# Groups of 896 instead of 512 edges in the first edge stage, and the zeroing of the second table moved within the dense stage

### What does this kernel compute?

```python
agg = jax.ops.segment_sum(x[src], dst, num_segments=N)     # dst sorted, N = 100000
z = (1.0 + eps_gin) * x + agg                              # N x 256
t = relu(batchnorm(z @ W1 + b1, g1, bt1))                  # N x 512
u = relu(batchnorm(t @ W2 + b2 + x, g2, bt2))              # N x 256
y = layernorm(x + u)
support = y @ W.T
out = layernorm(y + segment_sum(edge_weight[:, None] * support[dst], src, N))
```

### Which lines change?

In the first stage a group has 7 x 128 = 896 edges instead of 4 x 128: 28 groups instead of 49, with 196 gathers and 196 adds in both. There are two buffers for gathered rows instead of four, and 11 own buffers for the sums instead of 24, with four more in the memory of `xb`, used once each, after which the loads of `xb` follow. `comb` is one PSUM tile, computed and evicted in two halves, and ScalarE instead of VectorE spreads the keys. In the dense stage the seven zero stores that the loop leaves over stand in the first four steps of the ring instead of at the end.

```diff
@@ -19,9 +19,11 @@
 EG = 8
 EBUF = 6
 URING = 6
-KA = 4
-AROWS = 4
-ASUMS = 24
+KA = 7
+KA1 = 4
+AROWS = 2
+AOWN = 11
+ALENT = 4
 ASEL = 2
 
 
@@ -38,7 +40,7 @@
         s.C = -(-e // (128 * KA)) * KA
         s.NG = s.C // K
         s.NA = s.C // KA
-        assert s.NA * KA == s.C and s.NA > ASUMS + AROWS
+        assert s.NA * KA == s.C and s.NA > AOWN + ALENT + AROWS
         assert s.NG >= -(-s.NB // 2)
         s.ZR = 8
         s.NZ = -(-(n + 1 + KA * 128) // (128 * s.ZR))
@@ -145,7 +147,8 @@
         sbase = sb("sbase", [128, C], f32)
         picked = [sb(f"picked{s}", [128, K], i32) for s in range(ERING)]
         epsc = sb("epsc", [128, 1], f32)
-        upto = [sb(f"upto{k}", [128, (k + 1) * 128], f32) for k in range(KA)]
+        upto_all = sb("upto", [128, KA * 128], f32)
+        upto = [upto_all[:, (KA - 1 - k) * 128:KA * 128] for k in range(KA)]
         spare = sb("spare", [128, KA], f32)
         spare_i = sb("spare_i", [128, KA], i32)
 
@@ -157,23 +160,32 @@
 
 
         next_ph = ExitStack()
-        xb = [sb(f"xb{s}", [128, G, D], f32, next_ph) for s in range(XPRE)]
+        xlent = sb("xb", [128, XPRE * G * D], f32, next_ph)
+        xb = [xlent[:, s * G * D:(s + 1) * G * D].rearrange("p (g d) -> p g d", g=G) for s in range(XPRE)]
         x_loaded = [sem(f"x_loaded{s}") for s in range(XPRE)]
         ph = ExitStack()
         w2f = sb("w2f", [128, KH, D], f32, ph)
         lwf = sb("lwf", [128, KD, D], f32, ph)
         rows_x = [sb(f"rows_x{s}", [128, KA, D], f32, ph) for s in range(AROWS)]
-        sums = [sb(f"sums{s}", [128, KA, D], f32, ph) for s in range(ASUMS)]
+        sums = [sb(f"sums{s}", [128, KA, D], f32, ph) for s in range(AOWN)]
+        sums += [xlent[:, s * KA * D:(s + 1) * KA * D].rearrange("p (k d) -> p k d", k=KA) for s in range(ALENT)]
         sel = [[sb(f"sel{s}_{k}", [128, (k + 1) * 128], f32, ph) for k in range(KA)] for s in range(ASEL)]
         diag = sb("diag", [128, KA, 128], f32, ph)
         cnt = sb("cnt", [128, C], f32, ph)
         ddiff = sb("ddiff", [128, C], f32, ph)
         dbase = sb("dbase", [128, C], f32, ph)
-        keyrow = [ps(f"keyrow{s}", 512, ph) for s in range(2)]
-        comb = [ps(f"comb{s}", KA * D, ph) for s in range(2)]
-        lwp = ps("lwp", 512, ph)
-
-
+        keyrow = [ps(f"keyrow{s}", 1024, ph) for s in range(2)]
+        comb = ps("comb", KA * D, ph)
+
+        def sums_slot(g):
+
+            return g if g < AOWN + ALENT else (g - AOWN - ALENT) % AOWN
+
+        def sums_last(g):
+
+            return g - AOWN - ALENT if g < 2 * AOWN + ALENT else g - AOWN
+
+        HALVES = ((0, KA1), (KA1, KA))
 
         pool_passed, dve_passed = sem("pool_passed"), sem("dve_passed")
         const_loaded = sem("const_loaded")
@@ -212,7 +224,7 @@
         def select_chunk(k, key, row, to, count):
 
             return nc.vector.scalar_tensor_tensor(out=to[:, 0:(k + 1) * 128], in0=row[:, 0:(k + 1) * 128], scalar=key,
-                                                  in1=upto[k][:, :], op0=ALU.is_equal, op1=ALU.mult, accum_out=count)
+                                                  in1=upto[k], op0=ALU.is_equal, op1=ALU.mult, accum_out=count)
 
         with ph, nc.Block() as block:
             @block.sync
@@ -231,8 +243,8 @@
                 over(sp, 0, sh.NZ, RING, zero)
                 sp.wait_ge(table_zeroed, 16 * sh.NZ)
                 for s in range(XPRE):
-                    sp.wait_ge(sums_ready, NA - 2 * XPRE + 2 * s)
-                    sp.dma_start(xb[s][:, :, :].rearrange("p g d -> p (g d)"), block_of(xv, s, 128)).then_inc(x_loaded[s], 16)
+                    sp.wait_ge(sums_added, (AOWN + ALENT + 2 + s) * (16 * KA))
+                    sp.dma_start(xb[s].rearrange("p g d -> p (g d)"), block_of(xv, s, 128)).then_inc(x_loaded[s], 16)
 
             @block.scalar
             def _(act):
@@ -246,48 +258,64 @@
                 for j, v in enumerate((b2, g2, bt2)):
                     act.dma_start(rows2[:, j, :], v.rearrange("(a n) -> a n", a=1).to_broadcast([128, D])).then_inc(const_loaded, 16)
 
+                def spread_keys(g):
+
+                    after(act, keyrow_ready, g)
+                    for k in range(KA):
+                        c = g * KA + k
+                        last = nc.scalar.activation(diag[:, k, :], ident[:, :], ACT.Identity, scale=kdst[:, c:c + 1])
+                    last.then_inc(keys_spread, 1)
+
+                def evacuate(g, half):
+                    lo, hi = HALVES[half]
+                    act.wait_ge(comb_ready, 2 * g + half + 1)
+                    if half == 0 and sums_last(g) >= 0:
+                        act.wait_ge(sums_added, (sums_last(g) + 1) * (16 * KA))
+                    nc.scalar.copy(sums[sums_slot(g)][:, lo:hi, :],
+                                   comb[:, lo * D:hi * D].rearrange("p (k d) -> p k d", k=hi - lo)).then_inc(sums_ready, 1)
+
+                act.wait_ge(pool_consts, 3)
+                act.wait_ge(dve_c, 1)
+                spread_keys(0)
                 for g in range(NA):
-                    act.wait_ge(comb_ready, g + 1)
-                    after(act, sums_added, (g - ASUMS + 1) * (16 * KA))
-                    nc.scalar.copy(sums[g % ASUMS][:, :, :],
-                                   comb[g % 2][:, :].rearrange("p (k d) -> p k d", k=KA)).then_inc(sums_ready, 1)
+                    if g < NA - 1:
+                        spread_keys(g + 1)
+                    evacuate(g, 0)
+                    evacuate(g, 1)
 
             @block.gpsimd
             def _(pool):
                 nc.gpsimd.memset(ident[:, :], 0.0).then_inc(pool_consts, 1)
                 nc.gpsimd.memset(ones[:, :], 1.0)
-                for k in range(KA):
-                    made = nc.gpsimd.memset(upto[k][:, :], 1.0)
-                made.then_inc(pool_consts, 1)
+                nc.gpsimd.memset(upto_all[:, :], 1.0).then_inc(pool_consts, 1)
                 pool.wait_ge(pool_consts, 2)
                 nc.gpsimd.affine_select(out=ident[:, :], in_=ident[:, :], compare_op=ALU.not_equal, fill=1.0,
                                         base=0, pattern=[[-1, 128]], channel_multiplier=1)
-                for k in range(KA):
-                    own = upto[k][:, k * 128:(k + 1) * 128]
-                    nc.gpsimd.affine_select(out=own, in_=own, compare_op=ALU.is_ge, fill=0.0,
-                                            base=0, pattern=[[-1, 128]], channel_multiplier=1)
+                own = upto_all[:, (KA - 1) * 128:KA * 128]
+                nc.gpsimd.affine_select(out=own, in_=own, compare_op=ALU.is_ge, fill=0.0,
+                                        base=0, pattern=[[-1, 128]], channel_multiplier=1)
                 nc.gpsimd.iota(spare_i[:, :], pattern=[[128, KA]], base=N + 1, channel_multiplier=1).then_inc(pool_consts, 1)
                 pool.wait_ge(idx_loaded, 16 * 2 * LOADS)
 
                 def gather(c):
                     g, k = c // KA, c % KA
-                    after(pool, comb_ready, g - AROWS + 1)
+                    after(pool, comb_ready, 2 * (g - AROWS + 1))
                     pool.sem_inc(pool_passed, 1)
                     pool.indirect_dma_start(rows_x[g % AROWS][:, k, :], None, x,
                                             IOA(ap=gsrc[:, c:c + 1], axis=0)).then_inc(x_gathered[g % AROWS], 16)
 
                 def add(g):
-                    pool.wait_ge(sums_ready, g + 1)
+                    pool.wait_ge(sums_ready, 2 * g + 2)
                     pool.wait_ge(cnt_ready, g + 1)
                     pool.wait_ge(table_zeroed, 16 * sh.NZ)
                     after(pool, sums_added, g * (16 * KA))
                     pool.sem_inc(pool_passed, 1)
                     for k in range(KA):
                         c = g * KA + k
-                        pool.indirect_dma_start(agg, IOA(ap=tdst[:, c:c + 1], axis=0), sums[g % ASUMS][:, k, :], None,
+                        pool.indirect_dma_start(agg, IOA(ap=tdst[:, c:c + 1], axis=0), sums[sums_slot(g)][:, k, :], None,
                                                 compute_op=ALU.add).then_inc(sums_added, 16)
 
-                early = (ASUMS + AROWS) * KA
+                early = (AOWN + ALENT + AROWS) * KA
                 for c in range(early):
                     gather(c)
                 c = early
...
@@ -343,9 +366,7 @@
                 def group(g):
 
                     dve.wait_ge(keyrow_ready, g + 1)
-                    if g < NA - 1:
-                        spread_keys(g + 1)
-                    after(dve, comb_ready, g - ASEL + 1)
+                    after(dve, comb_ready, 2 * (g - ASEL + 1))
                     for k in range(KA):
                         c = g * KA + k
                         last = select_chunk(k, kdst[:, c:c + 1], keyrow[g % 2], sel[g % ASEL][k], cnt[:, c:c + 1])
@@ -355,8 +376,6 @@
                             aim2(g - 1)
                     last.then_inc(sel_ready, 1)
 
-                dve.wait_ge(dve_c, 1)
-                spread_keys(0)
```

(29 more changed lines are left out.)

### What did one profiled run look like?

The page is one execution under the profiler, slowest core; times in us unless marked ns, Lnnn a source line. Parts: engine busy times, 40 slices in busy tenths (PEclk is TensorE's granted clock), DMA queues, the critical chain, the costliest instruction groups (busy, mean ns, idle before and its releaser), DMA issues. The chain is left out here.

```text
span 5377.6 us, 84319 instructions
## 1 busy us (share of the span) xinstructions
PE 4010.2 (75%) x26830; PEld 2976.2 (55%) x26830; DVE 3798.5 (71%) x6291; ACT 3021.6 (56%) x5248; POOL 2525.8 (47%) x1586
## 2 busy tenths in 40 slices
PE   8133327887999999999999999976766555555553
PEld 6122224444677777777777777755655555455553
DVE  4111108998677777777777777766655489999998
ACT  1000003443566666666666666644443389999999
POOL 7167770000566666666666666657777600000000
PEclk9666669999999999999999999988888777777776
DMA  9955559997455555555555555546666589999997
GB/s 397 425 133 86 85 75 370 410 410 309 169 211 211 211 208 207 208 207 210 209 207 207 207 207 207 209 173 118 118 131 154 120 316 393 397 394 396 398 394 268
DMA packets 342642, 1312.66 MB, mean 244 GB/s; under 512 B 46066, under 2 KB 98034, under 8 KB 267194
## 3 DMA queue, kind: packets, MB, share of 16 engines
q1 hardware_dynamic: 198358, 873.99, 42.6%
q0 software_dynamic: 98752, 230.92, 18.5%
q10 hardware_dynamic: 45428, 206.53, 9.5%
HBM read 821.77 MB, written 489.49 MB: 244 GB/s over the span
## 5 line engine op out<-in xcount | busy, mean ns | idle before, releaser
L779 DVE TENSOR_TENSOR tl<-tf,th 128x512 f16<-128x512 f32 (+1 forms) x784 | 1053.8, 1399 | 267.6 <-ACT th L734 267.6
L824 POOL TENSOR_TENSOR usum<-usum,ub 128x1024 f32<-128x1024 f32 x196 | 643.7, 3284 | 668.3 <-DVE ub L792 668.2
L705 PE MATMUL pc<-w2h,th 128*128 128x256 f16 x3136 | 854.8, 273 | 1.4 <-DVE ub L792 1.4
L707 PE MATMUL pc<-w2h,tl 128*128 128x256 f16 x3136 | 854.8, 273 | 0.0
L706 PE MATMUL pc<-w2l,th 128*128 128x256 f16 x3136 | 854.8, 273 | 0.0
L1250 PE MATMUL wr<-ident,wt 128*128 128x128 f32 x1568 | 316.5, 368 | 440.7 <-ACT wt L1274 440.6
L746 ACT ACTIVATE sq<-ub 128x1024 f32<-128x1024 f32 x196 | 207.2, 1057 | 777.2 <-DVE ub L792 777.2
L731 ACT ACTIVATE tf<-pt,bias,scale 128x512 f32<-128x512 f32 (+1 forms) x784 | 612.8, 782 | 9.8 <-PE pt L695 9.7
L734 ACT ACTIVATE th<-pt,bias,scale 128x512 f16<-128x512 f32 (+1 forms) x784 | 617.2, 787 | 0.0
L397 PE MATMUL comb<-rows_x,sel 128*128 128x256 f32 x980 | 278.9, 451 | 445.7 <-DMA rows_x<-in_x,gsrc 288.0
L827 POOL TENSOR_TENSOR qsum<-qsum,sq 128x1024 f32<-128x1024 f32 x196 | 548.4, 2798 | 0.0
(11 more groups left out here) (181 smaller groups left out, 9652.1 us busy)
## 6 DMA issues: line engine op xcount, KB each, us to landing
agg<-zrows SPq DMA_DIRECT2D x198, 1024.0 KB, 12.1
xb<-in_x SPq DMA_DIRECT2D x195, 512.0 KB, 9.5
ab<-agg SPq DMA_DIRECT2D x195, 512.0 KB, 8.8
xc<-in_x SPq DMA_DIRECT2D x195, 512.0 KB, 4.8
ac<-agg SPq DMA_DIRECT2D x195, 512.0 KB, 5.7
ubuf<-ub ACTq DMA_DIRECT2D x195, 512.0 KB, 5.0
un<-ubuf SPq DMA_DIRECT2D x97, 1024.0 KB, 9.3
xn<-in_x SPq DMA_DIRECT2D x97, 1024.0 KB, 7.4
```

Source lines behind the costliest of these rows:

```text
L705: nc.tensor.matmul(o, th[s][:, k, c], w2h[:, k, :], start=(k == 0), stop=False)
L707: last = nc.tensor.matmul(o, tl[s][:, k, c], w2h[:, k, :], start=False, stop=(k == KH - 1))
L779: nc.vector.tensor_tensor(tl[s][:, m, 0:n], tf[:, m, 0:n], th[s][:, m, 0:n], ALU.subtract).then_inc(tl_ready, 1)
L824: nc.gpsimd.tensor_tensor(usum[0:P], usum[0:P], ub[s][0:P], ALU.add).then_inc(usum_done, 1)
```

### How long did it take before?

| | us |
|---|---|
| time, median of 3 (range) | 5387.19 (5386.38 to 5387.28) |
| the profiled execution's own time | 5379.26 |
| its span in the trace | 5377.6 |
| busy: PE / PEld / DVE / ACT / POOL | 4010.2 / 2976.2 / 3798.5 / 3021.6 / 2525.8 |
| zero stores of the second table | 99, from 1459.1 to 3576.4 |

### What happened to the run time?

Run time went down by 0.79%.

| | before | after |
|---|---|---|
| time, median (range) | 5387.12 us (5386.38 to 5387.28) | 5347.93 us (5341.73 to 5348.31) |
| ratio after / before, 95% interval | | 0.9921 [0.9909, 0.9934] |
| span of the trace | 5377.6 us | 5346.5 us |

The account below looks back on a forecast made before the run. GpSimd was taken to bound the edge stage once the table is zeroed, and late zero stores the dense stage's end. Edge stage -14, dense end -11, extra bytes +1 give -24 us: 5363 us, range 5348 to 5380.

Parts of the forecast that it names:

- That GpSimd sets the edge stage's end once the table is zeroed: Edge stage: GpSimd's stretch from first scatter-add at 299.69 us to about 808.4, 509 us long, sets the end.
- the 196 adds keep their price: Edge stage: 196 scatters at 1.57 us each, 0.30 between two, stay at 367 us.
- The waits between groups: Edge stage: boundaries fall from 48 to 27; last ones without gathers, about 3.4 us each, fall from three to one.
- nearly hidden: Edge stage: where two gathers lie between groups, the landing of the old adds hardly shows.
- irregular waits: Edge stage: small irregular waits, fewer with fewer groups, put at 6 us saved.
- The gathers: nine us less between the adds: Edge stage: 77 instead of 84 gathers left after the zeroing, at 1.0 + 0.3 us: 9 us less.
- The last group's longer matmuls: Edge stage's last group: matmuls grow from 10 to 28, about 20 us; last add waits roughly 8 us more.
- That TensorE finishes the first 16 groups by 240 us: Edge stage: first 16 groups, 12.5 us of matmuls and 2 of the rest each, take an estimated 240 us.
- its way to the other side: Edge stage: two row buffers delay TensorE past 300 us, late adds slip 40 us, time 5403 us; slower 0.05.
- The dense stage's end: 11 us gained, with 3 us for the change of stage: Dense stage's end: moving seven zero stores removes GpSimd's 14.79 us idle, block's change still about 3 us: 11 us saved.
- the stores cost nothing in the early steps: Dense stage: stores move to early steps, which are TensorE's; more bytes there and among the gathers may return 1 us.

### Why was the prediction right in direction and too small?

The forecast was 5363 us, a gain of 24; measured were 5347.93 us and a gain of 39.2. The main cause of the measured gain is in the first edge stage: GpSimd stops less often, and for less time, between two groups of scatter-adds for those of the earlier group to land. Groups of 896 edges have 27 such boundaries instead of 48, and have three gathers in 25 of them, which fill the 3.2 us from the end of a group's last add's issue until the next add can be issued. The waits, counted beyond the 0.30 us that stand before every issue, fell from 30.6 to 6.1 us, and the stage's adds, from the first to the last, from 508.7 to 471.7 us. With groups of 512 edges and the buffers that go with them put back, and all else of the change kept, the kernel took 5380.33 us, 32.4 more.

- **That GpSimd sets the edge stage's end once the table is zeroed, and that the 196 adds keep their price.** Right for the price: 1.56 to 1.57 us each in both kernels, and one issue follows the other. In the kernel after it is no longer the zeroing that lets the first add go, but the gathers ahead of it (below).
- **The waits between groups: 7 us saved in the last ones, and 6 more for irregular ones, the waits with two gathers "nearly hidden".** This is the step that failed, a term that was mis-sized. The forecast had 13 us saved here and 8 lost in the last group's longer wait, 5 in all; measured were 24.5 us saved, the longer last wait taken off. The rows behind it were read at three places and not summed. In the kernel before, a boundary with two gathers costs 0.32 us, and there were 39 (12.4 us); one with a single gather costs 1.57 us, and there were six (9.4 us), which the forecast had only within its 6 us for irregular waits, where 84 gathers over 45 boundaries cannot be two at each. Three with none cost 2.93 us each (8.8 us). These prices are one rule. An add lands 3.8 us after its issue begins, 2.2 us after the issue ends, and the next group's first add starts 1.0 us after that landing. Of these 3.2 us each gather in between fills about 1.3, 0.30 stand before any issue, and the rest is wait. The Trainium skill, DMA: Bandwidth & Descriptors, Rules for kernel authors, tells why the wait has to be there where two groups add to the same row: an accumulating DMA reads its destination and writes it later, and another DMA's write to the same bytes that lands in between is lost, so one waits for the earlier DMA's semaphore. No run here left it out. The same page of the Trainium skill, Anatomy of one DMA, fits a DMA issued from GpSimd with 2.0 us plus its bytes at 436 GB/s, an estimate of 2.3 us for 128 KB; the adds of the kernel before landed in 3.6 to 5.1 us, with a median of 3.8, so here the measured number is used.
- **The gathers: nine us less between the adds.** Right: seven fewer, at 1.0 us busy and 0.30 us of gap. Beside that the remaining issues were a little shorter, 3.4 us in all, which nothing in the forecast had.
- **The last group's longer matmuls: 8 us lost.** Right in kind, too large: the last group waited 5.1 us beyond the gap, 2.2 more than a boundary without gathers did before. Its 56 matmul records took 15.03 us, at a mean granted clock of 0.80 in the 16 us around them, where about 20 were assumed for a slower clock. The landing of its last gather (3.7 us from the start of its issue) and the eviction (1.7 us from the last matmul to the add) came to 5.4 us where 5 were assumed.
- **That TensorE finishes the first 16 groups by 240 us.** Wrong, and worth 7 us the other way: they ended at 314.7 us. The first group started at 29.9 us, which the 240 us left out. The forecast's sum of all matmuls of the stage, 279 us times 1.6, was too large: they took 377 us. The matmuls took 12.25 us in the fastest groups, as forecast, but the keys, which ScalarE now spreads after its evictions, added 2.94 us of waiting to each. So about half of the groups came 16.8 us after one another instead of 14.5, and the others 18.3 to 20.0, with slower matmuls at a mean granted clock of 0.92 over the whole stretch. With only two buffers for gathered rows the gathers ahead of the first add had to follow this pace and ended at 306.3 us, when the zeroes had landed at 299.7. The first add came at 306.6 us instead of 299.7. The loss that the forecast named as its way to the other side (40 us) did happen, at a sixth of that size. With the keys spread one group earlier a group took 15.0 us, and the kernel 5339.79 us (5338.76 to 5344.25, a range that overlaps the 5341.73 to 5348.31 of the changed kernel). The gathers then ended at 264.6 us, and the first add was held only by the zeroes, at 303.9 us, so of the 7 us this alone gives back 2.7: in that kernel the zeroes land 3.2 us later than in the changed one.
- **The dense stage's end: 11 us gained, with 3 us for the change of stage.** Right that the seven stores held the stage's end, wrong about what comes after them, and too large by 4 (the idle 14.79 us less 3 would even be 11.8): GpSimd's drain after its last addition takes 6.9 to 7.0 us, had been hidden behind the seven stores, and now ends last. SyncE was ready 11.1 us before it, at 3546.4 us against 3557.5. With this part of the change alone the kernel took 5381.12 us, 6.4 less. That the stores cost nothing in the early steps was right: from the dense stage's first load to GpSimd's last addition it is 2235.1 us before and 2235.0 after.

By the traces the edge stage gave 30 us (37 in the adds, less 7 at their start) where 14 were forecast, and the dense stage's end 6.8 where 11 were. (The traced execution of before was 8 us quicker than the timed ones, so the traces differ by 31 us and the medians by 39.) The error of the sum is the edge stage's waits. The start of the adds and the dense stage's end erred the other way and hid part of it.

### What carries over to other kernels?

Where one engine issues dependent transfers group by group, count what stands at each boundary: the wait is what is left of the landing when the last issue ends, and the time until the next issue can start, less the independent work between. So it goes with fewer boundaries and with an even share of other issues that fills each of them. Sum the small gaps over the whole stretch before you call them hidden; 39 gaps of 0.3 us and six of 1.6 were 70% of the waits here. A larger group also makes the pipeline ahead of it slower to fill: check that it is done before what it used to hide behind. And before taking work away at the end of a stage, look at what every engine does until all engines meet, its drain included: the second to arrive sets what can be gained.

### What did the runs show of the hardware that was not expected?

GpSimd's drain at the end of a stage is long: 7.0 us before and 6.9 us after at the dense stage's end, and 4.3 us before and 4.9 us after at the end of the first edge stage. At the dense stage's end SyncE's takes 7 ns, ScalarE's 14 ns, VectorE's 1.3 us and TensorE's 2.2 us, in both kernels. What GpSimd's drain waits for, no run here shows. Here it starts 0.2 to 0.5 us after GpSimd's last addition has ended, and it has to be added to that engine's end.
